# Cross attention block: VectorE's order of work changed, query-key products on GpSimd

### What does this kernel compute?

```python
S, B, H = hidden_states.shape        # the attended axis S has 4 entries (the batches), B has 1024
ln1_out = _layernorm(hidden_states, ln1_weight, ln1_bias)
qkv = jnp.einsum('sbh,oh->sbo', ln1_out, qkv_weight)
q, k, v = ...                # 16 query heads, 4 key/value heads, repeated 4 times
scores = jnp.einsum('sbhd,tbhd->bhst', q, k) * scale
causal = jnp.tril(jnp.ones((S, S), bool))
scores = jnp.where(causal, scores, jnp.finfo(scores.dtype).min)
probs = jax.nn.softmax(scores, axis=-1)
attn = jnp.einsum('bhst,tbhd->sbhd', probs, v).reshape(S, B, H)
hidden_after_attn = hidden_states + jnp.einsum('sbh,oh->sbo', attn, proj_weight)
ln2_out = _layernorm(hidden_after_attn, ln2_weight, ln2_bias)
x = ln2_out.reshape(-1, H)
gate = jax.nn.softmax(jnp.einsum('th,eh->te', x, router_weight), axis=-1)
top_probs, top_idx = jax.lax.top_k(gate, TOP_K)      # 2 of 8 experts
# then each expert's gelu MLP, weighted and added
```

### What does the change do?

A three-deep buffer `x_pair` takes the products of q and k, which GpSimd now computes; VectorE keeps the sum over each head. The maximum and its subtraction are split off into `below_top`. VectorE's list of calls is reordered, as are TensorE's and ScalarE's, and on GpSimd the scatter of batch 1 comes before `deviation` of batch 3. The helpers `grouped`, `shared` and `tiles` only move upwards in the file.

```diff
@@ -2188,6 +2188,7 @@
         q = K.sb("x_q", [P, NT, QW], ctx=st)
         k = K.sb("x_k", [P, NT, KW], ctx=st)
         vv = K.sb("x_v", [P, NT, KW], ctx=st)
+        pp = K.sb("x_pair", [P, 3, TPB, QW], ctx=st)
         pd = K.sb("x_prod", [P, 2, TPB, QW], ctx=st)
         at = K.sb("x_attended", [P, 2, TPB, QW], ctx=st)
         aT = K.sb("x_attendedT", [P, 4, CH], ctx=st)
@@ -2204,8 +2205,8 @@
         op = [K.ps(f"x_ops{i}", [P, CPT, D], st) for i in range(2)]
         turn_bank = [K.ps("n1d_ps", [P, CPT, P], st)]
         M.router_banks(st, 1)
-        (w_in, wp_in, mm, qkv_out, below_max, exped, attended, turned, t_out, p_mm, added, score, chain) = K.sems(
-            st, "cross", "w_in", "proj_in", "qkv_mm", "qkv_out", "below_max", "exp", "attended", "turned",
+        (w_in, wp_in, mm, qkv_out, paired, below_max, exped, attended, turned, t_out, p_mm, added, score, chain) = K.sems(
+            st, "cross", "w_in", "proj_in", "qkv_mm", "qkv_out", "paired", "below_max", "exp", "attended", "turned",
             "turned_out", "proj_mm", "added", "score", "chain")
         (aff_in,) = K.sems(st, "n1dw", "affine_in")
         with nc.Block() as block:
@@ -2218,15 +2219,46 @@
                 M.load_router(sp, A)
                 sp.wait_ge(aff_in, 32)
 
+            def grouped(ap):
+
+                return ap.rearrange("p t (g r d) -> p (t g) r d", r=R, d=HD1)
+
+            def shared(ap):
+
+                return bc(ap.rearrange("p t (g d) -> p (t g) d", d=HD1), 2, R)
+
+            def tiles(s):
+                return slice(s * TPB, (s + 1) * TPB)
+
             @block.gpsimd
             def _(pool):
+                def pair(s, t):
+
+                    n = first[s] + t
+                    pool.wait_ge(qkv_out, (s + 1) * TPB // 2)
+                    if n >= 3:
+                        pool.wait_ge(score, n - 2)
+                    nc.gpsimd.tensor_tensor(grouped(pp[:, n % 3]), grouped(q[:, tiles(s), :]),
+                                            shared(k[:, tiles(t), :]), ALU.mult).then_inc(paired, 1)
+
                 M.constants(pool)
+                pair(0, 0)
+                pair(1, 0)
+                pair(1, 1)
+                pair(2, 0)
+                pair(2, 1)
                 N.deviation(pool, 0)
+                pair(2, 2)
+                pair(3, 0)
+                pair(3, 1)
                 N.deviation(pool, 1)
+                pair(3, 2)
+                pair(3, 3)
+                M.scatter(pool, N, 0, 0, TPB)
                 N.deviation(pool, 2)
-                M.scatter(pool, N, 0, 0, TPB)
+                M.scatter(pool, N, 1, 0, TPB)
                 N.deviation(pool, 3)
-                for b in range(1, B):
+                for b in range(2, B):
                     M.scatter(pool, N, b, 0, TPB)
                 M.wait_scattered(pool)
 
@@ -2274,14 +2306,14 @@
                 projections(3)
                 output_products(1)
                 router(0)
-                output_products(2)
                 M.prefix(pe, 0)
                 router(1)
-                output_products(3)
+                output_products(2)
                 M.prefix(pe, 1)
                 router(2)
+                output_products(3)
+                M.prefix(pe, 2)
                 router(3)
-                M.prefix(pe, 2)
                 M.prefix(pe, 3)
 
             @block.scalar
@@ -2323,38 +2355,27 @@
                 exponentials(1)
                 turned_out(0)
                 projections_out(3)
-                exponentials(2)
                 turned_out(1)
                 N.normalised_even(act, 0)
+                exponentials(2)
                 affine(0)
-                exponentials(3)
                 M.exponentials(act, 0)
-                turned_out(2)
                 N.normalised_even(act, 1)
                 M.totals(act, 0)
                 affine(1)
+                exponentials(3)
+                M.exponentials(act, 1)
+                turned_out(2)
+                M.totals(act, 1)
+                N.normalised_even(act, 2)
+                affine(2)
+                M.exponentials(act, 2)
                 turned_out(3)
-                N.normalised_even(act, 2)
-                M.exponentials(act, 1)
-                M.totals(act, 1)
-                affine(2)
+                M.totals(act, 2)
                 N.normalised_even(act, 3)
-                M.exponentials(act, 2)
                 affine(3)
-                M.totals(act, 2)
                 M.exponentials(act, 3)
                 M.totals(act, 3)
-
-            def grouped(ap):
-
-                return ap.rearrange("p t (g r d) -> p (t g) r d", r=R, d=HD1)
-
-            def shared(ap):
-
-                return bc(ap.rearrange("p t (g d) -> p (t g) d", d=HD1), 2, R)
-
-            def tiles(s):
-                return slice(s * TPB, (s + 1) * TPB)
 
             @block.vector
             def _(dve):
@@ -2368,15 +2389,15 @@
                     ins.then_inc(chain, 1)
                     dve.wait_ge(chain, count)
 
-                def scores(s):
-
-                    dve.wait_ge(qkv_out, (s + 1) * TPB // 2)
-                    for t in range(s + 1):
-                        p = pd[:, t % 2]
-                        step(v.tensor_tensor(grouped(p), grouped(q[:, tiles(s), :]), shared(k[:, tiles(t), :]),
-                                             ALU.mult))
-                        v.tensor_reduce(sc[:, first[s] + t, :], p.rearrange("p t (h d) -> p (t h) d", d=HD1), AX.X,
-                                        ALU.add).then_inc(score, 1)
+                def reduce_pair(s, t):
+
+                    n = first[s] + t
+                    dve.wait_ge(paired, n + 1)
+                    v.tensor_reduce(sc[:, n, :], pp[:, n % 3].rearrange("p t (h d) -> p (t h) d", d=HD1), AX.X,
+                                    ALU.add).then_inc(score, 1)
+
+                def below_top(s):
+
                     dve.wait_ge(score, first[s] + s + 1)
                     f = first[s]
                     top = sc[:, f, :]
@@ -2426,31 +2447,41 @@
                     dve.wait_ge(added, 2 * (s + 1))
                     N.statistics(dve, s)
 
-                scores(0)
-                scores(1)
+                reduce_pair(0, 0)
+                below_top(0)
+                reduce_pair(1, 0)
                 weighted(0)
-                scores(2)
+                reduce_pair(1, 1)
+                below_top(1)
+                reduce_pair(2, 0)
                 finish(0)
                 weighted(1)
+                reduce_pair(2, 1)
                 N.normalised_odd(dve, 0)
-                scores(3)
+                reduce_pair(2, 2)
+                below_top(2)
+                reduce_pair(3, 0)
+                finish(1)
                 M.shift_logits(dve, 0)
-                finish(1)
+                reduce_pair(3, 1)
+                M.choose(dve, 0)
+                N.normalised_odd(dve, 1)
+                M.place(dve, 0)
+                reduce_pair(3, 2)
+                reduce_pair(3, 3)
+                below_top(3)
+                M.shift_logits(dve, 1)
                 weighted(2)
-                N.normalised_odd(dve, 1)
-                M.choose(dve, 0)
+                M.choose(dve, 1)
                 finish(2)
-                M.place(dve, 0)
+                M.place(dve, 1)
+                N.normalised_odd(dve, 2)
                 weighted(3)
-                N.normalised_odd(dve, 2)
-                M.shift_logits(dve, 1)
-                M.choose(dve, 1)
-                finish(3)
-                M.place(dve, 1)
-                N.normalised_odd(dve, 3)
                 M.shift_logits(dve, 2)
                 M.choose(dve, 2)
+                finish(3)
                 M.place(dve, 2)
+                N.normalised_odd(dve, 3)
                 M.shift_logits(dve, 3)
                 M.choose(dve, 3)
                 M.place(dve, 3)
```

### What did one profiled run look like?

How to read it: one execution, slowest core, us unless ns; L and a number is a source line. 1 busy time by engine, 2 the same in 40 slices (tenths; PEclk the granted TensorE clock), 3 DMA queues, 4 the chain that set the end, 5 groups by cost and what they waited for, 6 DMA issues and landing times. The chain is left out here.

```text
span 2056.4 us, 34421 instructions
## 1 busy us (share of the span) xinstructions
PE 1579.5 (77%) x11512; PEld 917.7 (45%) x11512; DVE 1339.0 (65%) x3318; ACT 1135.7 (55%) x2965; POOL 550.2 (27%) x615
## 2 busy tenths in 40 slices
PE   6799999999991699245999999999999735424910
PEld 3478777777771699221222222222222234323910
DVE  5655656656564322267999999999999287842523
ACT  3366766666651344142688888888888733111300
POOL 2133323524526400571001001001000020372056
PEclk9799999999995799666899999999999967556965
DMA  5144311211101676142000000000000000013832
GB/s 191 39 156 156 107 30 36 54 28 43 42 21 37 203 234 205 52 122 83 23 21 26 18 26 18 27 18 26 19 25 2 1 0 6 21 45 124 253 91 72
DMA packets 86203, 138.99 MB, mean 68 GB/s; under 512 B 18084, under 2 KB 57252, under 8 KB 85900
## 3 DMA queue, kind: packets, MB, share of 16 engines
q1 hardware_dynamic: 62860, 92.08, 15.2%
q0 software_dynamic: 11936, 34.49, 5.1%
q10 hardware_dynamic: 11232, 10.23, 1.4%
HBM read 75.51 MB, written 45.11 MB: 59 GB/s over the span
## 5 line engine op out<-in xcount | busy, mean ns | idle before, releaser
L2062 DVE TENSOR_REDUCE q_max<-s_ps 128x1 f32<-128x1024 f32 x512 | 598.2, 1219 | 14.0 <-PE s_ps L1953 6.8
L2043 ACT ACTIVATE probs<-s_ps 128x512 f32<-128x512 f32 x1024 | 535.5, 603 | 124.5 <-PE s_ps L1974 124.3
L1953 PE MATMUL s_ps<-k_stack,q_stack 64*128 64x512 bf16 x1024 | 351.2, 397 | 16.9 <-PEq L96 8.5
L1974 PE MATMUL s_ps<-q_stack,k_stack 64*128 64x512 bf16 x1024 | 319.5, 384 | 20.2 <-ACT probs L2043 15.8
L1988 PE MATMUL o_ps<-probs,v_aug 128*32 128x512 f32 x2048 | 273.6, 606 | 0.7 <-ACT probs L2043 0.7
L1974 PEld LDWEIGHTS s_ps<-q_stack,k_stack 64*128 64x128 bf16 x1024 | 78.6, 94 | 333.9 <-ACT probs L2043 281.9
L989 POOL TENSOR_TENSOR probs<-probs,p_rsum 128x512 f32<-128x512 f32 x128 | 132.9, 1038 | 325.8 <-DVE p_rsum L966 325.1
L869 ACT ACTIVATE probs<-s_biased,s_min 128x128 f32<-128x128 f32 (+1 forms) x512 | 197.7, 391 | 37.0 <-DVE s_min L960 35.6
L734 PE MATMUL score_ps<-k_pad,q_bd 128*128 128x128 f32 x1024 | 146.7, 287 | 0.0
L960 DVE CUSTOM_DVE_ANT_0 s_biased<-score_ps,nbias 128x128 f32<-128x128 f32 (+1 forms) x512 | 115.8, 282 | 41.8 <-PE score_ps L734 40.6
L1580 POOL CAST neg_max_parts<-neg_max 16x128 bf16<-16x128 f32 x32 | 9.0, 281 | 474.7 <-DVE neg_max L2070 474.7
(11 more groups left out here) (315 smaller groups left out, 2824.5 us busy)
## 6 DMA issues: line engine op xcount, KB each, us to landing
moe0b_wblock<-in_L_ffn_blocks SPq DMA_DIRECT2D x39, 578.0 KB, 3.9
moe_rows<-zero_rows POOLq DMA_DIRECT2D x18, 960.0 KB, 4.4
moe1b_wblock<-in_L_ffn_blocks SPq DMA_DIRECT2D x39, 256.0 KB, 3.5
v_shift<-v_tiles SPq DMA_DIRECT2D x32, 256.0 KB, 3.1
v_shift<-v_tiles SPq DMA_DIRECT2D x32, 224.0 KB, 3.6
qk_parts_dram<-qk_parts SPq DMA_DIRECT2D x16, 384.0 KB, 2.7
q_stack<-qk_parts_dram SPq DMA_DIRECT2D x192, 32.0 KB
k_stack<-qk_parts_dram SPq DMA_DIRECT2D x192, 32.0 KB
```

What stands on the lines that cost most here:

```text
L1953: mm = nc.tensor.matmul(s1[u % 2][:, c * CH:(c + 1) * CH], qs[head_rows(m), quad % 4, j, qt * P:(qt + 1) * P], ks[head_rows(m), quad % 4, ...
L1974: nc.tensor.matmul(bank_of("exp", 4 * k + pos)[:], ks[head_rows(m), quad % 4, j, kt * P:(kt + 1) * P], qs[head_rows(m), quad % 4, j, half ...
L2043: nc.scalar.activation(pr[:, k % 2, HEADS[pos], :], bank_of("exp", n)[:], ACT.Exp).then_inc(sm["exp"], 1)
L2062: v.tensor_reduce(mx[:, h % 4, col:col + 1], s1[u % 2][:], AX.X, ALU.max).then_inc(sm["maxed"], 1)
```

### What were the times without the change?

| | us |
|---|---|
| time, median of 3 runs (2055.79 to 2059.46) | 2058.5 |
| span of the profiled execution | 2056.4 |
| cross attention and routing: first projection to the last choice of rows | 1703.5 to 1824.5 |
| VectorE busy, 1701 to 1825 | 99.3 of 124 |
| GpSimd busy, 1701 to 1825 | 39.3 of 124 |
| TensorE busy, 1701 to 1825 (granted clock 0.71, then 0.70, 0.64, and 0.50 from 1765 on) | 62.7 of 124 |

### What happened to the run time?

The edit hardly moved the run time (-0.22%).

Measured on the same chip, in turn with the kernel before:

| | before | after |
|---|---|---|
| time, median | 2058.24 us (2055.79 to 2060.27, 9 runs) | 2053.8 us (2052.22 to 2054.95, 9 runs) |
| ratio after/before, 95% interval | | 0.9978 [0.9968, 0.9988] |
| span of the profiled execution | 2056.4 | 2052.0 |
| first product of q and k | 1709.6 on VectorE | 1709.7 on GpSimd (VectorE's first sum at 1712.1) |
| first scatter | 1776.0 | 1772.1 |

The account below looks back on a forecast made before the run. The prediction took GpSimd's issue of 64 scatters, held up by batch 3's power, to end the stage: 20.2 us gained less 6.6 us for the later start, about 13.6 us net, giving 2045 us, range 2036 to 2054.

Parts of the forecast that it names:

- What sets the end: GpSimd's queue: the stage ends when 64 indirect DMAs are issued; scatters out before batch 3's power, and its time, count.
- The size of a scatter: GpSimd's indirect DMAs: one costs 1.26 us, so sixteen more issued before batch 3's power gain 20.2 us.
- The walk through the new order: New order at old durations: batch 0's scatter near 1757, batch 1's about 1786, batch 3's power about 1810, remaining 32 at 1811.3.
- The products on GpSimd: Ten query-key products, estimated 2.1 us each, 21 us together, fall into GpSimd's waiting before its first scatter, off the path.
- The sum: End of the stage: 20.2 us gained by sixteen scatters, 6.6 us lost by the later start, about 13.6 us net.
- The term for the later start of the last scatters: GpSimd after batch 3's power: the remaining scatters start at 1811.3 instead of 1804.67, losing 6.6 us.
- The way to a slower end: GpSimd products of 4 us or more stall VectorE; batch 3's power 26 us later, scatters end 6 us later, about 2064 us.
- The predicted time: Whole kernel: likeliest 2045 us, range 2036 to 2054 us; chance of faster by over 0.2% 0.86.

### Why was the prediction right and wrong?

The main cause of the small gain (4.4 us where 13.6 were forecast) is that VectorE stood still while GpSimd computed the products: its own instructions grew by 14.5 us, more than the 12.2 us of products that it had given away. "Batch 3's power" below is GpSimd's `deviation` of batch 3, behind which the scatters that are left must wait. A kernel of another set of runs is compared with the change as measured; where it matters, the difference follows with each kernel taken against the kernel before of its own set.

- **What sets the end: right.** The forecast was that the stage ends when GpSimd has issued its 64 scatters, and that the gain is the number issued before batch 3's power less the delay of that power. After the change 32 instead of 48 remained, which took 20.8 us less, and they started 17.15 us later; the last scatter started 3.7 us sooner, and the kernel gained 4.4 us. With only the scatter's place put back it took 2072.75 us, 19 us more (21 against its own kernel before). With only the scatter moved in the old kernel it took 2069.87 us, 13 us more than before. So the moved scatter alone is not enough, nor is the rest of the change without it.
- **The size of a scatter: a little low.** It was put at 1.26 us from sixteen that start between 1775.99 and 1795.79. These are fifteen steps in 19.80 us, 1.32 us each; the 48 behind them took 1.28 us each. The term came out as 20.8 us instead of 20.2.
- **The walk through the new order: right within 3 us where the products cost nothing.** It put batch 0's first scatter at 1757, batch 1's at 1786, batch 3's power at 1810 and the last 32 scatters at 1811.3. With the products left out altogether these came at 1757.5, 1784.0, 1807.2 and 1809.1, and the kernel took 2040.0 us, 16.2 us less than before, where 13.6 had been forecast for the change. Batch 3's rows, for which it reckoned no margin, were placed at 1838.2 after the change, 3.9 us ahead of their first scatter at 1842.1.
- **The products on GpSimd: the step that failed.** The prediction said that they fall into time in which GpSimd waited and "are off the path unless they run far over 3 us each". They ran 2.3 us each (two that met VectorE's instructions 3.35) and did fall into its waiting time, and that was not the question: while one runs, VectorE's instructions with two inputs in SBUF, and its copies and scalings from SBUF to SBUF, stand still. Eight groups of instructions grew by 14.5 us. With the same order and the products on VectorE the kernel took 2046.25 us, 7.5 us less than the change (5.4 against its own kernel before), and when GpSimd then computed the ten products as well, for nobody, it took 2058.42 us, 12.2 us more (11.5).
- **The sum.** Forecast +20.2 - 6.6 = 13.6 us; measured +20.8 - 17.15 = 3.7. The term for the later start of the last scatters was 10.5 us too small. From the kernel without products to the change that start moves by 1821.82 - 1809.08 = 12.7 us, all of it from the products on GpSimd.
- **The way to a slower end: named, with the wrong mechanism.** It was to be products of 4 us or more with VectorE waiting on each. VectorE waited for one of them by a semaphore only at the start (2.4 us). The other stalls stood inside the durations of its own instructions.
- **The predicted time.** 2045 us is close to what the new order gives with the products on VectorE, 2046.25 us, but that is no merit: there VectorE has the 12.2 us of products that the prediction had taken off it. The measured 2053.8 us lies at the very end of the range.

Up to batch 3's power, which came 6.9 us later in the change than with the products on VectorE, the difference divides like this. VectorE is busy 2.3 us more (14.5 of standing still less 12.2 of products). It waits 2.4 us for the first product, with nothing to overlap, and 3.2 us longer for the router's logits, and 0.7 us less for projections; the rest is small. The longer wait for the router is not a slower TensorE: from the turning of batch 1 to the first logits 14.8 to 14.9 us pass with the products on GpSimd, on VectorE or left out, and VectorE has fewer products of its own to fill that time. For the same reason products that cost nothing would not have given 12.2 us: leaving them out altogether, against having them on VectorE, made the kernel 6.3 us faster. Not settled are the 0.7 us that the kernel gained beyond its last scatter, and what the new order of TensorE and ScalarE is worth without that of VectorE.

### What carries over to other kernels?

Before work moves from VectorE to GpSimd, ask what VectorE will execute at that time: a tensor_tensor of f32 in SBUF that met a product here paid with the rest of it, about 2 us each time, so products that take 2.3 us on GpSimd cost more than the 1.22 us each that they took away. In this kernel an idle GpSimd was a place for such work only where VectorE waited or summed over heads, and, as far as one instruction shows, where it read one of its two inputs from PSUM. Ask too what the time freed on VectorE is worth: here about half of it became waiting for TensorE. Where one engine issues a long run of DMAs in program order, look for what that queue waits for and put runs that are ready ahead of it; then check that no other engine's order waits for what was put behind.

### What did the runs show of the hardware?

A stall by exclusion looks like work: VectorE's instruction of 0.29 us is shown with 2.33 us and no idle time before it, and its busy share rises. The mean of a group hides it. In the view of groups of instructions of the stretch 1709 to 1765 after the change, kept apart by shape, the value product and the sum that met a product of GpSimd stand once each with 3.24 us, and the first value products, which did not stand still, with 1.23:

```profile
L2432 DVE TENSOR_TENSOR x_attended<-x_attended,x_prod 128x1024 f32<-128x1024 f32 x1 | 3.2, 3244 | 0.0
L2429 DVE TENSOR_TENSOR x_prod<-x_v,x_scores 128x1024 f32<-128x1024 f32 x1 | 3.2, 3243 | 0.0
...
L2429 DVE TENSOR_TENSOR x_attended<-x_v,x_scores 128x1024 f32<-128x1024 f32 x2 | 2.5, 1225 | 0.1
```

Not every GpSimd instruction that reads SBUF excludes VectorE for its whole length. The power of 128x8 takes 1.68 us, and in the kernel before a two-input instruction ran within it, undisturbed at 0.29 us (timeline of both engines):

```profile
1802.80 1.68 POOL L145 TENSOR_TENSOR n1d_rstd<-n1d_ve,neghalf 128x8 f32<-128x8 f32 x1 [5.72 <-DVE n1d_ve L140]
...
1803.49 0.29 DVE L1289 TENSOR_TENSOR moe_picked<-moe_slots,moe_hot 128x128 f32<-128x128 f32 x1
```

Nor did an instruction that reads one of its inputs from PSUM wait: after the change the subtraction of the router's maximum from logits in PSUM began at 1761.68, inside two products that ran from 1759.49 to 1764.14, and took its 0.22 us:

```profile
1759.49 4.65 POOL L2241 TENSOR_TENSOR x_pair<-x_q,x_k 128x1024 f32<-128x1024 f32 x2
```
```profile
1761.68 0.22 DVE L1217 TENSOR_TENSOR moe_lg<-moe_logits_ps,moe_mx 128x64 f32<-128x64 f32 x1
```
